# Late ternary weight chunks scaled and turned by VectorE in 32 by 32 blocks, instead of scaled by GpSimd and transposed by TensorE

**Trace summary.** How to read it: one execution, slowest core, us unless ns; L and a number is a source line. 1 busy time by engine, 2 the same in 40 slices (tenths; PEclk the granted TensorE clock), 3 DMA queues, 4 the chain that set the end, 5 groups by cost and what they waited for, 6 DMA issues and landing times.

```text
span 992.8 us, 20672 instructions
## 1 busy us (share of the span) xinstructions
PE 976.2 (98%) x8762; PEld 693.2 (70%) x8762; DVE 682.8 (69%) x1137; ACT 517.8 (52%) x892; POOL 264.4 (27%) x136
## 2 busy tenths in 40 slices
PE   7999999899999999999999999999999999999998
PEld 6666666588985555589885444444447999999987
DVE  6636553744474999869988999999977664565501
ACT  4777766321224455532328787788887434434410
POOL 2100000000028011001244556556665322322200
PEclk9999999999999999999999999999999999999999
DMA  9335331211112432232334334334235545546431
GB/s 283 110 133 193 122 113 50 85 44 44 44 43 81 123 100 84 77 106 86 96 139 181 111 123 138 130 107 125 96 122 187 183 136 192 184 146 214 133 112 43
DMA packets 66555, 119.56 MB, mean 120 GB/s; under 512 B 5728, under 2 KB 35424, under 8 KB 66336
## 3 DMA queue, kind: packets, MB, share of 16 engines
q1 hardware_dynamic: 66464, 118.25, 36.5%
HBM read 92.80 MB, written 25.17 MB: 119 GB/s over the span
## 4 chain that ended last, share of the span: by engine, by line
PE 88%; DVE 7%; issue 3%; ACT 1%; POOL 1%; DMA 0%; DVEq 0%; SPq 0%; POOLq 0%
PE pj L905 23%; PE pj L854 22%; PE pj L446 19%; PE pj L678 11%; PE tr L413 6%; PE pj L488 2%; PE sc L536 2%; PE sc L510 2%; DVE xs L1830 1%; PE sc L433 1%; DVE wb L1781 1%; DVE gsum L1778 1%; POOL xnat L355 1%; DVE stats L1836 1%; DMA xs<-in_x 0%
## 5 line engine op out<-in xcount | busy, mean ns | idle before, releaser
L905 PE MATMUL pj<-ternP,hsplit 128*128 128x256 bf16 x2048 | 228.2, 273 | 0.0
L378 POOL TENSOR_TENSOR wb<-wb,gscale 128x1024 bf16<-128x1024 bf16 x64 | 124.1, 1938 | 372.0 <-DVE wb L1783 372.0
L905 PEld LDWEIGHTS pj<-ternP,hsplit 128*128 128x128 f16 x2048 | 199.1, 98 | 22.7
L678 PE MATMUL pj<-owt,ot_hi 128*128 128x256 f16 x1024 | 169.8, 273 | 0.6 <-DVE xs L1830 0.6
L854 PE MATMUL pj<-xf_lo,ternP 128*128 128x512 f16 x512 | 155.1, 380 | 0.0
L854 PE MATMUL pj<-xf_hi,ternP 128*128 128x512 f16 x512 | 155.0, 379 | 0.0
L446 PE MATMUL pj<-xt_hi,wboth 128*128 128x512 f16 x512 | 148.2, 380 | 0.8 <-DVE xt_lo L1506 0.6
L678 PE MATMUL pj<-owt,ot_lo 128*128 128x256 f16 x512 | 139.7, 273 | 0.0
L1339 ACT ACTIVATE turned<-tr,up 128x128 bf16<-128x128 bf16 x256 | 69.3, 382 | 98.8 <-PE tr L413 98.8
L1778 DVE TENSOR_REDUCE gsum<-wb 128x16 f32<-128x1024 bf16 x64 | 77.6, 1213 | 45.9 <-ACT wb L1324 45.7
L678 PEld LDWEIGHTS pj<-owt,ot_hi 128*128 128x128 f16 x1024 | 99.1, 98 | 12.6 <-issue 0.6
(11 more groups left out here) (186 smaller groups left out, 1347.7 us busy)
## 6 DMA issues: line engine op xcount, KB each, us to landing
wf<-in_L_ffn_W_fc SPq DMA_DIRECT2D x32, 512.0 KB, 3.9
ternary_kept<-turned SPq DMA_DIRECT2D x64, 256.0 KB, 2.0
ternP<-ternary_kept SPq DMA_DIRECT2D x64, 256.0 KB, 2.9
wf<-in_L_ffn_W_proj SPq DMA_DIRECT2D x32, 512.0 KB, 4.7
scan<-in_L_attn_w_qkv SPq DMA_DIRECT2D x9, 512.0 KB, 5.3
xs<-in_x SPq DMA_DIRECT2D x8, 512.0 KB, 11.4
wnat<-in_L_xattn_Wq SPq DMA_DIRECT2D x8, 512.0 KB, 3.7
scan<-in_L_xattn_Wout SPq DMA_DIRECT2D x8, 512.0 KB, 6.1
```

Source lines behind the costliest of these rows:

```text
L378: nc.gpsimd.tensor_tensor(part, part, gscale[u][:, :].unsqueeze(2).to_broadcast([P, GR, GROUP]), ALU.mult).then_inc(tern_ready, 1)
L678: last = nc.tensor.matmul(part, ot[op][:, k, i * P:(i + 1) * P], owt[pair][:, :, wp, k, :], start=(k == 0 and op == wp and i % 2 == 0), st ...
L905: last = nc.tensor.matmul(pj[s][n][:, (i % 2) * WIDE:(i % 2 + 1) * WIDE], hsplit[:, blk, part, i * P:(i + 1) * P], ternP[c // 2 % 2][:, :, ...
```

**Starting point.**

| | before |
|---|---|
| time, median of 3 runs | 995.23 us (995.1 to 995.54) |
| profiled execution, its own time | 994.81 us |
| span in its profile | 992.8 us |
| TensorE busy | 976.2 us (98%) |
| VectorE busy | 682.8 us (69%) |
| ScalarE busy | 517.8 us (52%) |
| GpSimd busy | 264.4 us (27%) |
| DMA, mean over the span | 120 GB/s |

**Reference program.**

```python
def _ternary_weight(w, group_size):              # group_size = 64
    wb = w.astype(jnp.bfloat16)
    wg = wb.reshape(-1, group_size)
    scale = jnp.clip(jnp.mean(jnp.abs(wg), axis=-1, keepdims=True), 1e-08, None)
    q = jnp.clip(jnp.round(wg / scale), -1.0, 1.0)
    qs = (q * scale).reshape(w.shape).astype(w.dtype)
    return w + jax.lax.stop_gradient(qs - w)

x = x + cross_attention(layernorm(x), ctx_512, ...)
x = x + self_attention(layernorm(x), ...)
xn = layernorm(x)
w1 = _ternary_weight(W_fc, 64)                   # W_fc: 4096 x 1024
h = jnp.square(jax.nn.relu(jnp.einsum('bsd,hd->bsh', xn, w1)))
hn = _rms_norm(h)                                # over the 4096 hidden values of a row
w2 = _ternary_weight(W_proj, 64)                 # W_proj: 1024 x 4096
x = x + jnp.einsum('bsh,dh->bsd', hn, w2)
```

**Patch.** For chunks 37 to 63 (`TURNED_HERE = made_in(HB) - 1 = 37`) the transposes leave TensorE. VectorE transposes in blocks of 32 by 32 (`turn_ternary`), taking two neighbouring bf16 values as one f32 element, one instruction of 128 x 512 for each chunk. The four-way part of the transposition across partitions is done by the load: four DMAs of 32 rows each put the column quarters on partition quarters. ScalarE separates the pairs as it scales (`weigh_ternary`, eight instructions as before, now from SBUF). For chunks 38 to 63 the multiplication by the group scales moves from GpSimd to VectorE. Since the pairs make the order of the contraction elements of W_proj another one, the W_fc rows are loaded in that order too (row stride 8), and chunks 32 to 36, still transposed by TensorE, take their columns with stride 8.

```diff
--- before.py
+++ after.py
@@ -221,6 +221,7 @@
         ternT = [ternP[r // 2][:, r % 2] for r in range(4)]
         wf = [at("wf0", WB + 20480, [P, D], F32), at("wf1", CX + 4096, [P, D], F32)]
         wb = [at(f"wb{r}", CX + 8192 + 2048 * r, [P, D], BF16) for r in range(3)]
+        paired = [at(f"paired{u}", WB + 4096 + 2048 * u, [P, KD // 2, P], F32) for u in range(2)]
         turned = [at(f"turned{u}", o, [P, KD, P], BF16) for u, o in enumerate((WB + 24576, CX + 14336))]
 
 
@@ -252,6 +253,7 @@
         tern_stored = [sem(f"tern_stored{u}") for u in range(2)]
         ternT_in = [sem(f"ternT_in{r}") for r in range(4)]
         ternT_used = sem("ternT_used")
+        tern_turned, tern_weighed = sem("tern_turned"), sem("tern_weighed")
 
         tr_full = [sem(f"tr_full{b}") for b in range(2)]
         tr_free = [sem(f"tr_free{b}") for b in range(2)]
@@ -305,6 +307,21 @@
                 return None
             return READY + full - full // 4 + (step - full)
 
+        TURNED_HERE = made_in(HB) - 1
+        BLOCK = 32
+        QUAD = P // BLOCK
+
+        def wf_loads(c):
+            late = max(0, (c - TURNED_HERE) // 2 + 1)
+            return 16 * (c // 2 + 1) + 16 * (QUAD - 1) * late
+
+        def by_blocks(c):
+            pairs = wb[c % 3][:, :].bitcast(F32)
+            return pairs.rearrange("p (a n k) -> p k a n", a=QUAD, k=KD // 2)
+
+        def columns(c, m):
+            return wb[c % 3][:, :].rearrange("p (n k) -> p k n", k=KD)[:, m]
+
         def par(t):
             return slice(t, t + 1) if isinstance(t, int) else bass.ds(t, 1)
 
@@ -395,7 +412,7 @@
                 if 1 <= c < HB + 1:
                     accumulate_square(c - 1)
                 made = made_in(c)
-                if made is not None and made < CHUNKS:
+                if made is not None and made <= TURNED_HERE:
                     scale_ternary(made, made % 2)
 
 
@@ -749,8 +766,8 @@
                 if c >= CHUNKS:
                     return
                 pe.wait_ge(tern_ready, c + 1)
-                turned_in[c] = transpose_group([wb[c % 3][:, m * P:(m + 1) * P] for m in range(KD)], identb,
-                                               lambda t: t[:, :].bitcast(BF16))
+                turned_in[c] = transpose_group([wb[c % 3][:, m * P:(m + 1) * P] if c < HB else columns(c, m)
+                                                for m in range(KD)], identb, lambda t: t[:, :].bitcast(BF16))
 
             def output_projection(p):
                 output_start(p)
@@ -911,8 +928,6 @@
                         last.then_inc(z_full, 1)
                     elif i == TT - 1:
                         last.then_inc(ternT_used, 1)
-                    if i % 4 == 3:
-                        ternary_transposes(made_in(c + i // 4) - 1)
 
             def sum_squares():
                 pe.wait_ge(acc_done, HB + 1)
@@ -1010,15 +1025,26 @@
                     return
                 d2, q = divmod(c - HB, 2 * Q)
                 wait_if(sp, wb_ready, c - 1)
-                load_w(wf[c % 2][:, :], rows_of(w1, c) if c < HB else
-                       w2[cols(2 * d2 + q % 2), q // 2 * D:(q // 2 + 1) * D], wf_in[c % 2])
+                if c < HB:
+                    rows = w1.rearrange("(q n k) d -> q k n d", q=Q, k=KD)[c // KD, c % KD]
+                    sp.dma_start(wf[c % 2][:, :], rows).then_inc(wf_in[c % 2], 16)
+                elif c < TURNED_HERE:
+                    load_w(wf[c % 2][:, :], w2[cols(2 * d2 + q % 2), q // 2 * D:(q // 2 + 1) * D], wf_in[c % 2])
+                else:
+                    for b in range(QUAD):
+                        row = (2 * d2 + q % 2) * P + b * BLOCK
+                        part = w2[row:row + BLOCK, q // 2 * D:(q // 2 + 1) * D].rearrange("o (a f) -> a o f", a=QUAD)
+                        load_w(wf[c % 2][:, cols(b, D // QUAD)], part, wf_in[c % 2])
 
             def keep_ternary(c):
 
                 if c >= CHUNKS:
                     return
-                b, n = turned_in[c]
-                sp.wait_ge(tr_free[b], n)
+                if c < TURNED_HERE:
+                    b, n = turned_in[c]
+                    sp.wait_ge(tr_free[b], n)
+                else:
+                    sp.wait_ge(tern_weighed, c - TURNED_HERE + 1)
                 load_w(tern_kept[c], turned[c % 2][:, :, :].rearrange("p k n -> p (k n)"), tern_stored[c % 2])
 
             def load_ternary(c):
@@ -1320,7 +1346,7 @@
 
                 if c >= CHUNKS:
                     return
-                act.wait_ge(wf_in[c % 2], 16 * (c // 2 + 1))
+                act.wait_ge(wf_in[c % 2], wf_loads(c))
                 nc.scalar.activation(wb[c % 3][:, :], wf[c % 2][:, :], ACT.Copy).then_inc(wb_ready, 1)
 
             def take_ternary(c):
@@ -1339,6 +1365,19 @@
                         last = nc.scalar.activation(turned[c % 2][:, k, :], src[:, k * P:(k + 1) * P], ACT.Copy,
                                                     scale=up2[:, blk:blk + 1])
                 last.then_inc(tr_free[b], 1)
+
+            def weigh_ternary(c):
+
+                if c >= CHUNKS:
+                    return
+                act.wait_ge(tern_turned, c - TURNED_HERE + 1)
+                act.wait_ge(tern_stored[c % 2], 16 * (c // 2))
+                for k in range(KD):
+                    blk = (c - HB) % Q * KD + k
+                    src = paired[c % 2][:, k // 2, :].bitcast(BF16).rearrange("p (n two) -> p two n", two=2)[:, k % 2]
+                    last = nc.scalar.activation(turned[c % 2][:, k, :], src, ACT.Copy,
+                                                scale=up2[:, blk:blk + 1])
+                last.then_inc(tern_weighed, 1)
 
             def output_projection(p):
                 weight_block = out_weight_high
@@ -1478,7 +1517,7 @@
             for c in range(HB, CHUNKS):
                 made = made_in(c)
                 to_bf16(made + 1)
-                take_ternary(made - 1)
+                weigh_ternary(made - 1)
                 if c == HB + 4:
                     act.wait_ge(ms_ready, 1)
                     nc.scalar.activation(sdev[:, :], vareps[:, :], ACT.Sqrt).then_inc(rms_root, 1)
@@ -1781,6 +1820,11 @@
                 link(nc.vector.tensor_tensor(w, w, ginv[:, :].unsqueeze(2).to_broadcast([P, GR, GROUP]), ALU.mult))
                 link(nc.vector.tensor_scalar(w, w, 1.0, -1.0, ALU.min, ALU.max))
                 nc.vector.tensor_scalar(w, w, ROUND, ROUND, ALU.add, ALU.subtract).then_inc(tern_ratio, 1)
+                if c > TURNED_HERE:
+                    dve.wait_ge(tern_ratio, c + 1)
+                    dve.wait_ge(tern_ready, c)
+                    nc.vector.tensor_tensor(w, w, gscale[u][:, :].unsqueeze(2).to_broadcast([P, GR, GROUP]),
+                                            ALU.mult).then_inc(tern_ready, 1)
                 if hidden:
                     link(nc.vector.tensor_tensor(gsq[:, :], gscale[u][:, :], gscale[u][:, :], ALU.mult))
                     link(nc.vector.reduce_sum(bound[:, par(c % 4)], gsq[:, :], AX_X))
@@ -1955,6 +1999,17 @@
                     nc.vector.scalar_tensor_tensor(part, pj[i // 4][i % 4 // 2][:, (i % 2) * WIDE:(i % 2 + 1) * WIDE],
                                                    rstd[:, i:i + 1], part, ALU.mult, ALU.add).then_inc(z_added, 1)
 
+            def turn_ternary(c):
+
+                if c >= CHUNKS:
+                    return
+                dve.wait_ge(tern_ready, c + 1)
+                if c == TURNED_HERE:
+                    dve.wait_ge(sq_ready, HB - 1)
+                wait_if(dve, tern_weighed, c - TURNED_HERE - 1)
+                nc.vector.transpose(paired[c % 2][:, :, :].rearrange("p k (a n) -> p k a n", a=QUAD),
+                                    by_blocks(c)).then_inc(tern_turned, 1)
+
             def mean_squares():
                 dve.wait_ge(sum_done, 1)
                 nc.vector.tensor_scalar(vareps[:, :], sc[0][:, 0:TT], 1.0 / HID, RMS_EPS, ALU.mult,
@@ -1966,6 +2021,7 @@
                 made = made_in(c)
                 if made < CHUNKS:
                     quantise(made, made % 2, False)
+                turn_ternary(made - 1)
                 if c == HB + 4:
                     mean_squares()
                 elif c == HB + 5:
```

**Estimate beforehand.** The prediction took TensorE to bound the kernel in the second product, busy 202 of 202 us. Removing 12.1 us of transposes from 995.2 us gave 983.1 us; it forecast 983.3 us, range 981.5 to 988.5.

**Outcome.** The edit cost 0.9% of the run time.

The changed kernel takes 1004.36 us in the median of its runs (1002.72 to 1004.99), the kernel before 995.28 us beside it; the ratio is 1.009 with a 95% interval of 1.0076 to 1.0104. It became 9 us slower.

What follows compares the result with a forecast made beforehand.

Steps and rivals of the forecast that it cites:

- four smaller loads: Loads of late W_proj chunks: four per chunk cost the DMA queues more, but these work at 52%; no time added.
- the lead: Loads of weight chunks in the second product: they run two chunks ahead.
- The transposes taken from TensorE: Second product: 27 groups of eight transposes at 0.45 us leave TensorE's stream, 12.1 us off the path that sets the end.
- VectorE's load: Second product: multiplications add 32 us, transposes 16 us; 112 us of 202 become 160 of about 190, still ahead of TensorE.
- the bound of 1.7 us: VectorE in the second product: at 1.7 us per transpose or less it would still fit.
- The rival named for slower: Strided-pair transpose costs 2.5 us, VectorE needs 212 us for 202, TensorE waits; end near 1005 us; chance of slower 0.06.
- the predicted sum of 983.1: Whole kernel: 995.2 us less the 12.1 us of transposes leaving TensorE gives 983.1 us.

**Why the prediction was wrong.**

The prediction said 983.3 us, in a range of 981.5 to 988.5; the kernel took 1004.4 us.

- **The main cause.** Each late weight chunk is now loaded by four DMAs whose source has the four column quarters as its outermost dimension. Such a load keeps about 4 of the 16 DMA engines busy. While these loads ran, the engines' mean share was 0.27 and they moved 97 GB/s, with 4.3 packets under way at a time; in a stretch of the kernel with the loads cut another way, with loads of the ring among them, it was 0.89, 277 GB/s and 14.3 packets, although a single packet took longer there, 0.067 us against 0.047. A chunk landed 7.5 to 8 us after the last of its four loads was issued, where a single straight load had taken 4.7 us. With the same bytes, the same number of DMAs and the same length of runs, but 128 rows as the outermost dimension, the kernel took 986.7 us; with the change's own contents cut so that 32 rows are outermost, 988.0 us. So the order of dimensions of the loads costs 16 to 18 us and turned a gain of 7 us into a loss of 9.
- **How it reached TensorE.** The prediction said that four smaller loads cost the queues more, but that these worked at 52% and loads ran two chunks ahead, and so put the cost of the loads at nothing. This is the step that failed: they cost 16 to 18 us. A mean share says nothing about the time in which one load lands, and the lead is no slack where it closes a loop: load, conversion (1.06 us), scaling of an earlier chunk (2.44 us), store, next load. The loop took 14.5 us for two chunks against 13.96 us of matmuls, more with a column reload in it (with a landing of 4.7 us instead of 8 the same sum gives an estimate of about 11), and the ring of four chunks ran empty. The DMA share even fell, from 0.52 to 0.48 in the window from 752 to 954 us, while the loads held the kernel up: while only such loads ran, about 12 of the 16 engines had nothing to do.
- **The transposes taken from TensorE.** This held: 27 groups of eight, 0.45 us each, 12.1 us in all. With the load in its old form, one DMA of straight rows, the kernel took 986.4 us against 995.0 us before. With the contents of the change cut by partition quarters, the second product took 7.0 us less than before (230.5 against 237.6 us), although it held 3.0 us of waits and 1.9 us at a lower granted clock: 12 us of work were gone from it.
- **VectorE's load.** The prediction sized the multiplication at 1.23 us, which it took, and the transpose at 0.6 us from half of a 1024-element pass; it took 1.10 us, almost twice that. This did not decide the outcome: the bound of 1.7 us, up to which VectorE would keep up, was not reached. With the multiplication left out altogether, the kernel with the loads of the change still took 1001.5 us, 3 us less than with it, and with straight loads VectorE did all its new work while TensorE kept its pace. The Trainium skill's page "Vector Engine (DVE) Microarchitecture Reference", in the section "The reshape front-end and per-opcode configuration", says that the transposing mode sustains one element per cycle and lane; at the 0.96 GHz of the page "VectorE: DVE Perf Modes", section "Specifications", this would be an estimate of 0.53 us for the 512 elements. The trace's 1.10 us, with pairs read 16 bytes apart, decides.
- **What starving TensorE costs beside the gaps.** Not in the prediction at all: of some 20 us lost in the second product, 13.4 were waits and 5 lay within three of the runs of matmuls. Behind waits of 2.3 to 2.8 us these started at a lower granted clock, such as 32 matmuls in 5.32 us in a stretch with a granted clock of 0.72 in the mean, where 64 had taken 6.98 us.
- **The rival named for slower.** It gave about the right time, 1005 us, for the wrong reason: a slow transpose and VectorE as the bound. VectorE was busy 162 of 202 us, and the transpose took 1.1 us, not 2.5. That the two times agree is chance.
- **What is left beside the main cause.** With good loads the kernel took 985.5 to 988.0 us, 2 to 5 us above the predicted sum of 983.1 (995.2 less the 12.1 of the transposes). With the contents of the change cut by partition quarters, the second product started 0.9 us later than before, TensorE waited 0.9 us and 2.1 us for chunks ahead of its second and third call of 128 matmuls, then never again, and another 1.9 us went at the lower clock behind the second wait. These add up to 5.8 us. The chunks of the second call, 34 and 35, were still transposed by TensorE; without the transposes in its stream TensorE is there 0.9 us sooner and finds them not yet loaded. The third call needs chunks 36 and 37, and SyncE loads these back, in program order, behind the store of chunk 38, which VectorE turns only after it has quantised chunk 39. That store was issued at 774.6 us, where before it was at 770.3. That these orders are what delays the two calls was read from the code and the timelines, not tried by itself.

**What to carry to other kernels.**

When a change cuts or reorders a load, look at the outermost dimension of both sides of each DMA: in these runs 32 and 128 served and 4 did not. In a profile, a DMA share that stands at a quarter for microseconds while something waits for a load is a sign of such a load. A mean DMA share of one half is no proof of room: work out the loop from load to next load, with its buffers, and compare it with the consumer's pace. If that margin is small (here about 11 us of 14), say in the forecast what landing time would use it up.

**What the runs showed of the hardware.**

- A DMA of 128 runs of 1 KB whose source is ordered as 4 x 32 x 256 elements moved 97 GB/s in a stretch at a DMA share of 0.27, and the same kernel with the sources ordered 32 x 4 x 256 had 277 GB/s at 0.89 under way, with loads of the ring among them. A packet took 0.047 us in the mean in the first stretch and 0.067 us in the second; 4.3 and 14.3 packets were under way at a time.
- Loads of the first order also hold up other transfers: 96 of the 128 packets of a store started within 1.2 us, the last 32 only after that, among the packets of such loads, and stores took 4.2 us to land instead of 2.2 us.
- Run length and number of DMAs hardly mattered: for 512 KB, one DMA of 4 KB runs gave a kernel of 986.4 us, one of 1 KB runs 985.5 us, four of 4 KB runs 987.6 us, four of 1 KB runs 986.7 us.
- VectorE's transpose of 128 x 512 f32 in blocks of 32 by 32, pairs read with a stride of 16 bytes, took 1.10 us, against 1.23 us for a bf16 multiplication of 1024 elements per partition.
